# Causal attention on eight cores: 52 of the row maxima take two key segments in one reduction, by way of the score buffers and ScalarE

## What was changed

For 26 pairs of heads (c = 2: 5, 2, 2, 2 for the four cells; c = 3: 6, 3, 3, 3), each at one tile of 128 queries, the units of key segment 0 are left out of the first pass: 26 pairs of two heads, 52 maxima. In their place a join computes q·k0 − q·k1 of both heads into a score buffer (segment 1's keys are negated once by GpSimd), ScalarE writes its positive part into `above`, and VectorE takes the maximum of q·k1 + above, which is the larger of the two scores, while it reads segment 1's unit. The joins take turns in the ring of the two score buffers with the score blocks, five units ahead of the first unit that reads them. GpSimd fills the columns of `pmax` that nobody writes.

```diff
+    def joined_groups(g):
+        c, n = cells[g]
+        if c < OWN_CHUNK:
+            return []
+        count = (5 if c == OWN_CHUNK else 6) if n == 0 else c
+        groups = TPC * PAIR - 1
+        return [divmod(1 + k * groups // count, PAIR) for k in range(count)]
...
+    AHEAD = 5
+    def with_joins(g, found, base):
...
+        kept = [item for item in found if len(item[2]) > 1 or not (group(item)[0] in pairs and group(item)[1] == 0)]
...
+            joins_before.setdefault(place(max(1, at[0] - AHEAD)), []).append(m)
...
-        todo = units(g)
+        todo = with_joins(g, units(g), len(peaks))
...
+    def peak_steps(some):
+        found = []
+        for w in some:
+            found += [("join", m, 0) for m in joins_before.get(w, [])]
+            found.append(("peak", w, 0))
+        return found
...
+    turns_taken = [step for step in steps if step[0] in ("scores", "join")]
+    turn_in_ring = {step: k for k, step in enumerate(turns_taken)}
+    JOIN_BUFS = 2
...
# TensorE
-                    pe.wait_ge(exp_done, START + 2 * b + half - 1)
+                    pe.wait_ge(exp_done, START + turn_in_ring["scores", b, half] - 1)
+                    r = turn_in_ring["scores", b, half] % 2
...
+                def join(m):
...
+                    pe.wait_ge(exp_done, START + k - 1)
+                    for keys in (kst[0], negated_k):
+                        for e in range(SHARE):
+                            h = SHARE * pair + e
+                            last = nc.tensor.matmul(score[k % 2][:, e, :],
+                                                    qst[c % BUFS][rows_of(h), column(n, h), P * i:P * (i + 1)],
+                                                    keys[rows_of(h), column(n, h), :],
+                                                    start=(keys is kst[0]), stop=(keys is negated_k))
+                    last.then_inc(scored, 1)
...
# GpSimd
+                    nc.gpsimd.tensor_scalar(negated_k[:, :, :], kst[1][:, :, :], -1.0, None, ALU.mult
+                                            ).then_inc(negated, 1)
...
+                        nc.gpsimd.memset(pair_columns[:, :, at:at + 1], LOWEST).then_inc(unread, 1)
...
# ScalarE
+                for k, (kind, which, half) in enumerate(turns_taken):
+                    if kind == "join":
+                        if which >= JOIN_BUFS:
+                            act.wait_ge(peak_read, START + joins[which - JOIN_BUFS][3] + 1)
+                        act.wait_ge(scored, START + k + 1)
+                        nc.scalar.activation(above[which % JOIN_BUFS][:, :, :], score[k % 2][:, :, :],
+                                             ACT.Relu).then_inc(exp_done, 1)
+                        continue
...
# VectorE
-                        if seg == cells[g][0]:
+                        if seg == 1 and (g, i, h) in join_of_column:
+                            m, e = join_of_column[g, i, h]
+                            dve.wait_ge(exp_done, START + turn_in_ring["join", m, 0] + 1)
+                            dve.sem_inc(gate, 1)
+                            last = nc.vector.tensor_tensor_reduce(out=sums[w % SLOTS][:, :], in0=src,
+                                                                  in1=above[m % JOIN_BUFS][:, e, :],
+                                                                  scale=1.0, scalar=LOWEST, op0=ALU.add, op1=ALU.max,
+                                                                  accum_out=dst)
+                        elif seg == cells[g][0]:
```

More of the change, by code:

```diff
@@ L963, in units, with left_out_up_to, group, place @@
         return [("unit", g, unit) for unit in found]
+    def joined_groups(g):
[5 more added lines that the diff above has]
+        return [divmod(1 + k * groups // count, PAIR) for k in range(count)]
+    def left_out_up_to(g):
+        return sum(len(joined_groups(before)) for before in range(g + 1))
+    AHEAD = 5
+    joins, join_of_column, joins_before = [], {}, {}
+    def with_joins(g, found, base):
+        pairs = joined_groups(g)
+        if not pairs:
+            return found
+        def group(item):
+            i, h, seg, _ = item[2][0]
+            return (i, h // SHARE), seg
+        def place(at):
+            return base + at + (1 if at >= BEFORE_TURN else 0)
+        kept = [item for item in found if len(item[2]) > 1 or not (group(item)[0] in pairs and group(item)[1] == 0)]
+        for key in pairs:
+            second = [item for item in kept if len(item[2]) == 1 and group(item) == (key, 1)]
+            last_seg = max(kept.index(item) for item in kept
+                           if len(item[2]) == 1 and group(item)[0] == key and group(item)[1] < cells[g][0])
+            kept = ([item for item in kept[:last_seg + 1] if item not in second] + second + kept[last_seg + 1:])
+        for key in pairs:
+            at = [w for w, item in enumerate(kept) if len(item[2]) == 1 and group(item) == (key, 1)]
+            assert len(at) == SHARE
+            m = len(joins)
+            joins.append((g, *key, place(at[-1])))
+            for e in range(SHARE):
+                join_of_column[g, key[0], SHARE * key[1] + e] = (m, e)
+            joins_before.setdefault(place(max(1, at[0] - AHEAD)), []).append(m)
+        return kept
     BEFORE_TURN = 3
@@ L1027, in attention_stage @@
     steps = []
+    def peak_steps(some):
[3 more added lines that the diff above has]
+            found.append(("peak", w, 0))
+        return found
     for b, todo, before in order():
         g, j = blocks[b]
-        steps += [("peak", w, 0) for w in todo[:before]]
+        steps += peak_steps(todo[:before])
         for x in range(3):
@@ L1036, in attention_stage @@
             share = (len(todo) - before + 2 - x) // (3 - x)
-            steps += [("peak", w, 0) for w in todo[before:before + share]]
+            steps += peak_steps(todo[before:before + share])
             before += share
@@ L1056, in attention_stage @@
         prob = [sb(f"prob{i}", [P, 2, CH]) for i in range(2 * PROBS)]
+        above = [sb(f"above{i}", [P, SHARE, CH]) for i in range(JOIN_BUFS)]
+        negated_k = sb("negated_k", [P, HP, CH], FP16)
         earlier = [EarlierInputs(nc, ctx, scr, b) for b in range(EARLIER_BUFS - 1)]
@@ L1090, in attention_stage @@
         table_there = sem("table_there")
+        negated = sem("negated")
+        unread = sem("unread")
         def earlier_of(j):
@@ L1186, in scores @@
                         keys = kst[j // TPC][rows_of(h), column(n, h), P * (j % TPC):P * (j % TPC + 1)]
-                        last = nc.tensor.matmul(score[half][:, e, 0:wd], keys,
+                        last = nc.tensor.matmul(score[r][:, e, 0:wd], keys,
                                                 qst[c % BUFS][rows_of(h), column(n, h), t0:CH],
@@ L1193, in scores @@
                                 rows, queries = rows_of(e), slice(HROWS * part, HROWS * (part + 1))
-                                last = nc.tensor.matmul(score[half][:, e, queries], first.pick[part][rows, :],
+                                last = nc.tensor.matmul(score[r][:, e, queries], first.pick[part][rows, :],
                                                         first.mask_kq[rows, :], start=False, stop=(part == 1))
+                    last.then_inc(scored, 1)
+                def join(m):
+                    g, i, pair, _ = joins[m]
+                    c, n = cells[g]
+                    k = turn_in_ring["join", m, 0]
+                    if m == 0:
+                        pe.wait_ge(negated, 1)
+                    pe.wait_ge(exp_done, START + k - 1)
+                    for keys in (kst[0], negated_k):
+                        for e in range(SHARE):
+                            h = SHARE * pair + e
[3 more added lines that the diff above has]
+                                                    start=(keys is kst[0]), stop=(keys is negated_k))
                     last.then_inc(scored, 1)
@@ L1201, in product @@
                     wd = CH - cut(c, j)
-                    pe.wait_ge(exp_done, START + 2 * b + 2)
+                    pe.wait_ge(exp_done, START + turn_in_ring["scores", b, 1] + 1)
                     if b == 0:
@@ L1241, in _ @@
                         scores(which, half)
+                    elif kind == "join":
+                        join(which)
                     elif kind == "product":
@@ L1276, in early_error, with negate_second_keys, leave_out @@
                                             x.vnext[:, i, :], ALU.subtract).then_inc(early_e_done, 1)
+                def negate_second_keys():
+                    pool.wait_ge(k_loaded[1], 16 * LOADS)
+                    pool.wait_ge(q_cleared[BUFS], SHARE)
+                    nc.gpsimd.tensor_scalar(negated_k[:, :, :], kst[1][:, :, :], -1.0, None, ALU.mult
+                                            ).then_inc(negated, 1)
+                def leave_out(g):
+                    if joined_groups(g):
```

(29 more changed lines are left out.)

## The computation

```python
xn = layernorm(x)                              # x: (4, 2048, 256), 16 heads of 16
q, k = split(xn @ W_attn)                      # v = xn, as heads
scores = q @ k.T / 4, causal
y = softmax(scores) @ v                        # the part that the change touches
e = v[1:] - y[:-1]                             # then a linear attention over e,
y2 = tril(qa @ ka.T) @ e                       # qa, ka from q and xn @ W_k2
x = x + y @ W_proj + y2 @ W_proj + channel_mixing(xn)
```

## The kernel as it stood

| | us |
|---|---|
| time, median of 3 (lowest to highest) | 559.61 (558.06 to 572.82) |
| profiled execution, span of the slowest core | 557.8 |
| spans of the eight cores | 552.6 to 557.8 |
| TensorE matmul busy | 494.5 (89%) |
| VectorE busy | 439.7 (79%) |
| ScalarE busy | 326.1 (58%) |
| GpSimd busy | 51.2 (9%) |

### Its profile

How to read it: one execution, slowest core, us unless ns; L and a number is a source line. 1 busy time by engine, 2 the same in 40 slices (tenths; PEclk the granted TensorE clock), 3 DMA queues, 4 the chain that set the end, 5 groups by cost and what they waited for, 6 DMA issues and landing times. The chain is left out here.

```text
span 557.8 us, 10960 instructions; the slowest of 8 cores (552.6 to 557.8 us)
## 1 busy us (share of the span) xinstructions
PE 494.5 (89%) x4108; PEld 197.9 (35%) x4108; DVE 439.7 (79%) x1165; ACT 326.1 (58%) x412; POOL 51.2 (9%) x106
## 2 busy tenths in 40 slices
PE   0969998797899999899999999999899998997997
PEld 0545766132323233222222132322322222434885
DVE  2477282986989999999999999999999995213674
ACT  1165443444546776677676767688687887783000
POOL 1731000200010100030000000000000000211222
PEclk9979999567969999999999999999999999999999
DMA  8326931144101600000704000000200001402001
GB/s 202 99 76 207 209 114 38 39 64 72 40 16 34 107 19 4 19 21 2 114 2 153 0 2 2 2 1 1 79 0 2 2 1 35 137 1 78 12 20 48
DMA packets 29158, 28.88 MB, mean 52 GB/s; under 512 B 3505, under 2 KB 28338, under 8 KB 29106
## 3 DMA queue, kind: packets, MB, share of 16 engines
q1 hardware_dynamic: 26626, 24.26, 17.9%
q10 hardware_dynamic: 1840, 1.84, 1.1%
q0 software_dynamic: 640, 2.10, 1.0%
HBM read 16.52 MB, written 11.54 MB: 50 GB/s over the span
## 5 line engine op out<-in xcount | busy, mean ns | idle before, releaser
L1322 ACT ACTIVATE prob<-score 128x1024 f32<-128x1024 f32 (+3 forms) x320 | 271.3, 895 | 120.5 <-PE score L1194 69.1
L1347 DVE TENSOR_REDUCE pmax<-slot 128x1 f32<-128x512 f32 x384 | 239.4, 682 | 7.5 <-PE slot L1159 7.1
L1159 PE MATMUL slot<-kst,qst 64*128 64x512 f16 (+3 forms) x640 | 188.6, 368 | 25.3 <-DVE pmax L1342 7.2
L1187 PE MATMUL score<-qst,kst 64*128 64x512 f16 (+3 forms) x640 | 151.5, 356 | 2.4 <-ACT prob L1322 2.1
L1210 PE MATMUL acc<-prob,val 128*17 128x512 f32 (+3 forms) x1280 | 151.9, 547 | 0.2 <-ACT yraw L1303 0.2
L1159 PEld LDWEIGHTS slot<-kst,qst 64*128 64x128 f16 x640 | 50.4, 95 | 207.2 <-DVE pmax L1347 126.0
L1342 DVE CUSTOM_DVE_ANT_0 sums<-slot,mask_qk 128x256 bf16<-128x256 f32 (+3 forms) x256 | 111.0, 485 | 5.2 <-PE slot L1159 2.8
L1187 PEld LDWEIGHTS score<-qst,kst 64*128 64x128 f16 x640 | 38.2, 95 | 22.8 <-ACT prob L1322 11.4
L1194 PE MATMUL score<-mask_kq,pick 64*128 64x64 f16 x512 | 44.5, 196 | 0.0
L1194 PEld LDWEIGHTS score<-mask_kq,pick 64*128 64x128 f16 x512 | 34.8, 99 | 11.5 <-issue 1.6
L1210 PEld LDWEIGHTS acc<-prob,val 128*17 128x17 f32 x1280 | 21.6, 96 | 36.3 <-issue 31.7
(11 more groups left out here) (156 smaller groups left out, 358.5 us busy)
## 6 DMA issues: line engine op xcount, KB each, us to landing
kst<-k_scratch SPq DMA_DIRECT2D x24, 128.0 KB, 4.2
qst<-q_scratch SPq DMA_DIRECT2D x24, 128.0 KB, 5.9
x_all<-x_in SPq DMA_DIRECT2D x4, 512.0 KB, 9.7
xn_scratch<-xn SPq DMA_DIRECT2D x4, 512.0 KB, 5.3
q_scratch<-part SPq DMA_DIRECT2D x8, 256.0 KB, 3.3
k_scratch<-part SPq DMA_DIRECT2D x8, 256.0 KB, 2.9
y_scratch<-yt POOLq DMA_DIRECT2D x8, 256.0 KB, 2.3
earlier<-y_scratch SPq DMA_DIRECT2D x3, 512.0 KB, 4.9
```

The source lines that it names most:

```text
L1159: last = nc.tensor.matmul(slot[w % SLOTS][:, at:at + wd], qst[c % BUFS][rows_of(h), column(n, h), P * i:P * (i + 1)], kst[seg][rows_of(h), ...
L1187: last = nc.tensor.matmul(score[half][:, e, 0:wd], keys, qst[c % BUFS][rows_of(h), column(n, h), t0:CH], start=True, stop=not diag)
L1322: nc.scalar.activation(prob[(2 * b + half) % (2 * PROBS)][:, :, 0:wd], score[half][:, :, 0:wd], ACT.Exp, scale=by).then_inc(exp_done, 1)
L1347: last = nc.vector.tensor_reduce(dst, src, AX.X, ALU.max)
```

## Expected

VectorE was taken to bound the kernel from 165 to 465 us; 559.6 − 30 us of VectorE relief + 10 us lost to joins gave about 540 us, stated as 541, range 532 to 553.

## On the chip

The kernel now needs 0.94% more time.

| | before | after |
|---|---|---|
| time, median (lowest to highest), us | 559.61 (558.06 to 572.82) | 566.17 (565.02 to 579.84) |
| ratio to before, 95% interval | | 1.0094 [1.0054, 1.0133] |
| profiled execution, span of the slowest core | 557.8 | 564.8 |
| VectorE busy, us | 439.7 | 421.2 |
| ScalarE busy, us | 326.1 | 349.4 |

A forecast was written before the change was run, and what follows sets the result against it.

The forecast's parts named there:

- VectorE bounds the attention stage from 165 to 465 us.: Between 165 and 465 us VectorE was taken to bound the kernel, busy 294.5 of 300 us.
- TensorE's high busy time was in part drain: TensorE's 281.1 of 300 us: part counted as drain, as two 512-column matmuls take 0.39 us together, three about 0.60.
- VectorE loses 32 us of reductions, and the additions cost 1.6 us more than what they replace: 30 us of relief, all of it time.: On VectorE: 52 removed reductions at 0.61 us save 32 us; 52 additions with a maximum cost 0.03 us more each.
- GpSimd is nearly idle there.: At the joins, GpSimd was called nearly idle; the sum charged no time for it.
- Each join costs 0.4 us net, 10 us in all.: In the two score buffers, the joins' turns hold TensorE up: about 0.4 us lost for each join, 10 us.
- The strongest way to the other side: In-order TensorE held 0.97 + 0.60 us by each of 26 joins: 41 against 30 us, about 571 us; slower by over 2%: 0.06.

## Review

### Why the prediction was wrong

The main cause: relief of the bounding engine was bought with turns in a ring that was as tight as that engine, and by one long GpSimd instruction that blocked it. In the traces the eight cells that have joins took 257.9 us before, 234.6 with the joins' matmuls and activations left out, and 255.4 with the change. So the relief of VectorE was worth 23.4 us there, and the 26 joins took 20.8 back. The negation of the keys on GpSimd lost 9.3 us in two earlier cells. Together −23.4 + 20.8 + 9.3 = 6.7 us, and the kernel became 6.6 us slower. The times of whole kernels say the same: 559.98 us for the kernel before in the same runs, 566.17 with the change, 559.58 with the negation on VectorE, 540.75 with the joins gone as well.

- *VectorE bounds the attention stage from 165 to 465 us.* Right for the kernel before: VectorE was busy 253.1 of the 257.9 us of the eight cells. That TensorE's high busy time was in part drain is supported too (with the joins left out the kernel took 540.75 us, 3.4% less), but TensorE was close behind. (The reading behind it, three matmuls in a row in about 0.60 us, holds in the trace, though the row shown for it counts only two: the third, of a first-pass unit, starts at the same 335.43 us.)
- *VectorE loses 32 us of reductions, and the additions cost 1.6 us more than what they replace: 30 us of relief, all of it time.* The work was priced rightly: with the joins left out VectorE's busy time in the eight cells fell by 29.8 us, from 253.1 to 223.3, and additions in a row started 0.61 us apart, as reductions do. That all of it becomes time was wrong. The cells became 23.4 us shorter, because VectorE then stood idle 11.3 us in them instead of 4.9, mostly waiting for units from TensorE.
- *GpSimd is nearly idle there.* This sentence stood in the place of a cost, and was the step that failed outright. The negation of the keys was in the diff, and was priced at nothing because GpSimd had room. It ran 10.55 us, and VectorE's tiny `tensor_scalar` on the negated maxima, issued 3.2 us after it, waited until it ended: 7.43 us in place of 0.17. The turn of the maxima hangs on it, so TensorE stood 7.2 us, and its granted clock was 0.71 from 195 to 210 us, where it is 1.00 without the stall. The two cells took 44.7 us instead of 35.4, and 37.2 with the negation moved to VectorE, where it took 1.22 us; the kernel then took 559.58 us, 6.6 less.
- *Each join costs 0.4 us net, 10 us in all.* The mechanism was named (the joins' turns in the two score buffers hold TensorE up); the term was mis-sized by about two. Measured in the eight cells: 20.8 us, 0.80 for each (18.8 us, 0.72 for each, by the kernels' times with the negation on VectorE). With the negation on VectorE it splits in the cells into 5.6 us for ScalarE's width (activations of 0.22 in place of 1.02 us), 4.8 us for TensorE's columns (matmuls of 32 in place of 512), and 10.0 us that stay with the bare turns; by the kernels' times 4.2, 3.2 and 11.4. The forecast had reasoned from ScalarE's busy shares (219 of 300 us in all, 8.8 and 12.7 of 15 us in two stretches) and took 0.4 us without a working. But an average does not tell whether a turn has room: with two buffers a turn can't start until the one two back has been read, and a late turn holds up, in TensorE's fixed order, the units that VectorE needs. TensorE's waits for ScalarE at the score buffers were 14.7 us without joins and 49.3 with them.
- *The strongest way to the other side: each join holds TensorE for its activation and its matmuls, 41 us, 571 us in all.* Near the measured 566 us by luck: the joins cost half of the 41 us, the relief was 23.4 and not 30, and the negation, which it did not mention, added 9.3.

Against the forecast of 540 us, the relief thus fell short by 6.6 us, the joins cost 10.8 more, and the negation added 9.3. Without the stall the kernel (559.58 us) was still outside the range of 532 to 553 us: the joins are the largest miss.

What stays open: why a turn with almost no work costs about 0.4 us. Its activation can account for up to 0.22. Moved in TensorE's order to directly before the products, the empty joins cost 2.1 us less in the eight cells, so their place explains a part and not the rest. Whole joins gained nothing there, and directly behind the products they made the kernel slower by 4.6 us. Whether a third score buffer would take the cost away was not tried. How much a circle of the three engines over the buffers between ScalarE and VectorE adds was measured: four buffers instead of two gave 1.6 us.

### What to carry to other kernels

When work moves off the bounding engine through a resource that two others already take in turns, price the turn and not only the work: run the kernel once with the new turns left out and once with empty ones, before tuning them. Expect relief to become time only until the next engine sets the pace: here 23 of 30 us. Compare the stage between two marks that every kernel has, and not only the kernels' times: here nearly all cores agreed on it within 0.1 us, and costs came apart that the total had mixed. Read every line of a diff that goes to an "idle" engine for what it locks: here a long GpSimd instruction on SBUF did no harm beside VectorE's reductions, but it held a small `tensor_scalar` on which the next stage waits. Place such one-off work where no such instruction falls into it, or give it to the engine that does it in a ninth of the time.

### What the runs showed of the hardware

- GpSimd took 10.55 us to negate 128 x 4096 fp16 values, VectorE 1.22 us for the same instruction: 8.6 times as long on GpSimd.
- VectorE's `tensor_scalar` on 128 x 16 values took 7.43 us instead of 0.17 and ended 0.04 us behind GpSimd's instruction, while its reductions from PSUM ran beside that instruction at their usual 0.68 us.
- The stall of TensorE took clock as well: after 7.2 us of standing still its mean granted clock was 0.71 in the stretch from 195 to 210 us, and 1.00 in the next. With the negation on VectorE, TensorE stood 1.7 us and its clock was 0.66 from 175 to 180 us, where the kernel before has 1.00.
- An addition with a maximum over 128 x 512 values is followed by a read of the accumulator of 0.08 us, which starts together with the next addition: additions in a row started 0.61 us apart, as reductions of the same size did.
- An activation of 128 x 64 values took 0.22 us, one of 128 x 1024 values 1.02 us, so that cutting the width by 16 saved 0.8 us.
